# Later load of x's second pair and reordered row sums in a gated feed-forward layer with quantised down projection

**Profiler page.** One profiled execution on the slowest core, in us unless ns is written; L12 is line 12 of the kernel. 1 busy time (PEld: TensorE's weight loads), 2 busy tenths in 40 slices (PEclk: granted clock), 3 DMA queues, 4 the chain that ended last, 5 costly groups with the idle time before them and its releaser, 6 DMA issues.

```text
span 1508.8 us, 30635 instructions
## 1 busy us (share of the span) xinstructions
PE 1456.6 (97%) x12164; PEld 1198.3 (79%) x12164; DVE 1000.3 (66%) x1349; ACT 708.1 (47%) x1158; POOL 330.1 (22%) x388
## 2 busy tenths in 40 slices
PE   6887999999999999999999999999999999999997
PEld 4776887878788787878878788887878878787883
DVE  6777875666667575766657667656666757676566
ACT  6777653535445353544435345343544535354342
POOL 3674121222211122221121212112221112222000
PEclk9999999999999999999999999999999999999999
DMA  5587777656565765557566565655556576555623
GB/s 152 188 259 238 217 184 206 186 147 186 156 214 185 195 192 148 179 160 221 166 182 178 152 216 156 196 185 148 185 155 215 185 198 194 144 180 166 192 106 84
DMA packets 175540, 271.42 MB, mean 180 GB/s; under 512 B 125248, under 2 KB 125824, under 8 KB 158400
## 3 DMA queue, kind: packets, MB, share of 16 engines
q1 hardware_dynamic: 174816, 269.39, 59.7%
q10 hardware_dynamic: 608, 0.30, 0.1%
HBM read 212.63 MB, written 27.39 MB: 159 GB/s over the span
## 4 chain that ended last, share of the span: by engine, by line
issue 66%; POOL 16%; PE 14%; DVE 1%; DMA 1%; ACT 1%; SPq 0%; POOLq 0%; DVEq 0%
PE banks L1250 11%; POOL xs L532 3%; PE banks L1391 3%; POOL ssum L524 2%; POOL ssum L526 2%; POOL ssum L516 1%; POOL rstd L483 1%; POOL xs L522 1%; POOL stage L490 1%; POOL ssum L517 1%; POOL tmpw L497 1%; POOL tmpw L507 1%; POOL stage L501 1%; POOL tmpw L504 1%; POOL xs L519 1%
## 5 line engine op out<-in xcount | busy, mean ns | idle before, releaser
L1250 PE MATMUL banks<-hT,wwin 128*128 128x256 f16 x7680 | 868.2, 273 | 29.1 <-DMA wwin<-ws_scratch 12.7
L1250 PEld LDWEIGHTS banks<-hT,wwin 128*128 128x128 f16 x7680 | 750.5, 98 | 124.2 <-DMA wwin<-ws_scratch 15.6
L1250 PE MATMUL banks<-hT,wres 128*128 128x256 f16 x3072 | 357.4, 273 | 2.2 <-DVE wres L892 2.0
L1250 PEld LDWEIGHTS banks<-hT,wres 128*128 128x128 f16 x3072 | 300.5, 98 | 40.3 <-DVE hT L1045 2.3
L913 DVE TENSOR_TENSOR tcd<-banks,tcd 128x512 f32<-128x512 f32 x128 | 88.5, 691 | 230.9 <-PE banks L1250 230.9
L1391 PE MATMUL banks<-tern,q 128*128 128x512 bf16 x960 | 214.5, 379 | 0.0
L943 DVE TENSOR_TENSOR runmax<-tcd,runmax 128x1024 f32<-128x1024 f32 x112 | 141.1, 1260 | 101.2 <-ACT tcd L657 101.2
L631 ACT COPY ta<-banks 128x512 f32<-128x512 f32 x128 | 75.0, 586 | 216.3 <-PE banks L1250 216.3
L1391 PEld LDWEIGHTS banks<-tern,q 128*128 128x128 bf16 x960 | 93.8, 98 | 103.5
L666 ACT ACTIVATE tcd<-tcd,unscale 128x512 f32<-128x512 f32 x128 | 92.5, 723 | 134.1 <-DVE tcd L913 132.7
L952 DVE TENSOR_TENSOR h<-h,banks 128x1024 f32<-128x1024 f32 x128 | 154.7, 1210 | 0.0
(11 more groups left out here) (120 smaller groups left out, 856.3 us busy)
## 6 DMA issues: line engine op xcount, KB each, us to landing
wwin<-ws_scratch SPq DMA_DIRECT2D x120, 1280.0 KB, 5.7
xres<-in_x_dram SPq DMA_DIRECT2D x68, 256.0 KB, 7.0
out_dram<-xres SPq DMA_DIRECT2D x128, 128.0 KB, 2.4
xin<-in_x_dram SPq DMA_DIRECT2D x60, 256.0 KB, 4.0
ws_scratch<-wwin SPq DMA_DIRECT2D x8, 1280.0 KB, 6.3
stage<-in_L_cond_up_w_dram SPq DMA_DIRECT2D x16, 512.0 KB, 4.7
sc<-scale_scratch SPq DMA_DIRECT2D x60, 128.0 KB, 3.8
q<-in_L_cond_down_w_dram SPq DMA_DIRECT2D x2, 1024.0 KB, 7.8
```

Source lines behind the costliest of these rows:

```text
L1250: last = pe.matmul(ps[:, jj * TH:(jj + 1) * TH], wtile(u, w, w_part, jj, k), hT[:, par, a, a_part, k, :], start=fresh and first, stop=jj = ...
```

**Timings so far.**

| | before |
|---|---|
| time, median of 3 runs | 1501.91 us |
| the profiled execution's own time | 1510.98 us |
| its span in the profile | 1508.8 us |
| mean granted TensorE clock | 0.996 |
| TensorE (PE) busy | 1456.6 us, 97% |
| VectorE (DVE) busy | 1000.3 us, 66% |
| ScalarE (ACT) busy | 708.1 us, 47% |
| GpSimd (POOL) busy | 330.1 us, 22% |
| load of streamed weights, 1280 KB, issue to landing | 5.7 us (median) |

**Task.**

```python
scale = cond @ norm_w.T + 1.0
ms = jnp.mean(x * x, axis=-1, keepdims=True)
h = x * (scale[:, None, :] * jax.lax.rsqrt(ms + EPS))
u = h @ up_w.T
val, gate = jnp.split(u, 2, axis=-1)
h = val * jax.nn.gelu(gate, approximate=False)
hq = act_quant(h)          # 8-bit steps, one scale per token
wq = weight_quant(down_w)  # -1, 0 or 1 times one scale
y = hq @ wq.T
return y + x
```

**Modification.** Three things move. The load of x's second pair (rows and scale rows) in groups 2 to 14 goes from the end of unit 4 of the loading program to unit 5, behind unit 5's weight load. The residual rows of the group before are loaded one pair in unit 1 and one in unit 2, where both stood in unit 1. In the preparation of group 0, ScalarE takes the row sums of the first unit's weights before it waits for the second pair's reciprocal root and scales that pair.

```diff
-            def load_residual(g):
-                for p in range(2):
-                    load_rows(xres[:, p, :, :], g, p, xres_loaded[p])
+            def load_residual(g, p):
+                load_rows(xres[:, p, :, :], g, p, xres_loaded[p])
...
                 for u in range(NU):
                     if more or u < NU - 1:
                         load_weights(n + u, u)
-                    if u == 1:
+                    if u in (1, 2):
                         sp.wait_ge(stored, 128 * g - 128)
-                        load_residual(g - 1)
+                        load_residual(g - 1, u - 1)
                     if more:
                         if u in (3, 7):
                             turn_first(g + 1, u // 4, par)
                         if u == 4:
                             turn_sums(g + 1, 0, par)
+                        if u == 5:
                             load_x(g + 1, 1)
...
                 for half in range(2):
                     square(2 * p + half, 2 * p + half, xres[:, p, half, :])
+                if p == 1:
+                    sum_rows(0, 0)
+                    sum_rows(0, 1)
                 act.wait_ge(rstd_ready, 2 * p + 2)
                 for half in range(2):
                     w = xres[:, p, half, :]
                     at = 2 * p + half
                     act.activation(w, w, ACT.Copy, scale=rstd[:, at:at + 1]).then_inc(xn_ready, 1)
-            sum_rows(0, 0)
-            sum_rows(0, 1)
```

More of the change, by code:

```diff
@@ L435, in _ @@
                 if u == 2:
-                    load_residual(0)
+                    load_residual(0, 0)
+                    load_residual(0, 1)
                 if u == 3:
@@ L459, in _ @@
             sp.wait_ge(stored, 128 * (G - 1))
-            load_residual(G - 1)
+            load_residual(G - 1, 0)
+            load_residual(G - 1, 1)
             store_group(G - 1)
```

**Estimate beforehand.** TensorE was taken to bound the steady groups, busy 97% of the span. Terms of 9.8 + 3.4 + 1 = 14 us when profiled, taken as 8 us, gave 1494 us, 8 times in 10 between 1486.5 and 1501.5.

**After the run.** The kernel needs nearly the same time, 0.48% less.

The kernel got faster by half a per cent: a median of 1495.17 us after the change (14 runs, 1492.94 to 1498.00) against 1501.67 us before (14 runs, 1496.16 to 1504.81). The ratio is 0.9952, with a 95% interval of 0.9939 to 0.9964, so about 6.5 us.

The account below looks back on a forecast made before the run.

Parts of the forecast that it names:

- these waits sit at unit 6, behind the load of x, and end when it moves: Groups 2 to 14, unit 6: TensorE's waits for streamed weights should end, 9.8 us of the 12.7 us in 8 waits.
- the load starts 3 us earlier and behind less data: Unit 5's weight load, put first in the queue, starts about 3 us earlier, as long as the longest wait, 3.0 us.
- 9.8 us of waits and 3.4 us of lower clock go: TensorE in groups 2 to 14: 9.8 us of weight waits end, and two following lower-clock stretches, 1.7 us each, go too.
- The step from 14 to 8 us: Whole kernel: 14 us gained in the profiled run, taken as 8 us because unprofiled waits may be shorter.
- the row sums bring 1 us: At the start, row sums fill ScalarE's 1.42 us idle before scaling x's second pair; estimated gain 1 us.
- splitting the residual load does nothing: Residual load: splitting it should have no effect, as its rows are needed only at the end of the group.
- The slower side: x 1.5 us late for ScalarE's copy in 13 groups: 19 us lost, about 1510 us; chance of slower 0.08.

**Why the prediction was right, and where it was off.**

The prediction was 1494 us, faster, between 1486.5 and 1501.5, and the kernel takes 1495.17 us: 6.5 us less than before, where 8 were forecast. The main cause of the outcome is the place of the weight load in the queue: with the load of x's second pair moved behind it and nothing else changed, the kernel took 1495.71 us against 1502.96 us, ratio 0.9947 (0.9927 to 0.9967), and TensorE's waits for streamed weights after 230 us went from 9.8 and 7.3 us, in two profiles of the kernel before, to none.

*That these waits sit at unit 6, behind the load of x, and end when it moves.* Right. After the change TensorE is busy for 1180.00 of the 1180 us between 215 and 1395 us.

*That the load starts 3 us earlier and behind less data.* The first half is what the change brings: the load is issued 1.8 us into unit 5, in place of 4.8. So in one group, read closely, it has 10.0 us until TensorE reads it (814.79 to 824.79), where before it had 7.2 (825.94 to 833.12, where the wait of 0.67 us began). The second half has to be read with care. The load landed no faster after the change, 7.1 us in the median against 7.1 and 6.8 in two profiles before; only its longest times fell, from 9.9 and 9.7 to 8.3 us. The rows of x right behind it account for little of that: in the run where they followed it at once too, but it was issued at its old place in the unit, with only 16-byte rows ahead, it landed in 6.1 us in the median, 0.4 us more than with almost no bytes of x near it. Another difference is the transposing DMA ahead of it. In the same group it was issued at 812.83 after the change and landed at 817.1, so the load was issued while it ran; before, it landed at 825.3, just ahead of the load's issue at 825.94. What share it has was not tested. The change wins by the earlier issue. But with the old order and the old, late issue, and only 16 bytes of each row of x and of the scale ahead, the load landed in 5.7 us and the kernel took 1496.09 us against 1501.99, the same gain. So the waits came of both together, the late issue and the bytes ahead of it, and taking either away ended them: issued 4.8 us into the unit, the load had about 7.2 us, and with 768 KB of x and scale rows ahead it landed in 5.6 to 9.9.

The Trainium skill, page "DMA: Bandwidth & Descriptors", section "Queues, rings and completion order", says that a DMA engine consumes the descriptors of one ring in the order of the ring. The runs agree: bytes put ahead in the same queue lengthen the landing of what stands behind, 6.8 and 7.1 us in the median against 5.7 without them.

*That 9.8 us of waits and 3.4 us of lower clock go, in the profiled run.* Right for that run. Between the profiled execution of before (1510.98 us) and that of after (1495.57 us) the stretch from the first down projection to the end shrank from 1283.97 to 1269.22 us, 14.75 us, about what these two terms sum to (13.2 us) and 1.5 us more. The lower clock was priced rightly: behind the waits of 2.01 and 2.81 us a block of 60 matmuls took 8.39 us, where it takes 6.72 without. Most of the 1.5 us is what a wait costs beyond its length: in a second profile of before the group with a wait of 2.62 us took 90.84 us in place of 88.05, and that with 1.17 us took 89.39, each about 0.2 us more than the wait. But that first execution of before was an unlucky one. The second one, of 1503.14 us, had 7.3 us of waits and no lower clock in these groups, and its stretch was 1277.54 us, 8.3 us above that of after. The step from 14 to 8 us for an ordinary run was about the right size, but no row gave the 8: 14 less the 9 us by which that run stood above the median would have been 5, and 6.5 was measured, so its closeness is in part luck. Its reason was loose too: the waits are not shorter for want of a profile, they change from one execution to the next with the landing of one load.

*That the row sums bring 1 us.* The mechanism is right in the trace, and the first product starts 1.73 us earlier (21.54 in place of 23.27 us). In the time this term is not seen: with the row sums moved alone the kernel took 1502.25 us against 1502.96, ratio 0.9993 (0.9976 to 1.0009). The start of group 0's down projection, some 224 us into the run, does not show it either. With the sums moved it came at 225.02 us (the sums alone), 224.18 (the whole change) and 222.26 (four small loads added to it); without, at 224.83 and 223.46 (the kernel before, twice), 224.44 (the load of x moved alone) and 225.41 (few bytes of x). The two sets spread by 2.8 and 2.0 us. The clock does not tell them apart: the first 160 us hold stretches of 20 us at a granted clock of 0.83 to 0.92 in profiles of both kinds (60 to 80 us: 0.92 with the sums moved alone, 0.91 with the load moved alone). Where the 1.7 us go is left open.

*That splitting the residual load does nothing.* It was not tried alone. Without it and without the row sums the kernel is as fast as with both, so no effect of it can be seen.

*The slower side: x, now behind 1280 KB of weights, too late for its squares on ScalarE and so for a copy that TensorE waits for.* It did not come about, and it was close. After the change x landed 10.5 to 12.3 us into unit 5 in the 13 groups, and its squares begin 12.1 us into it. When four loads of 16-byte rows were put ahead of the weight load and x so landed about 2 us later, the kernel took 1508.37 us, 0.35% slower than before, with a wait of TensorE for ScalarE's copy in all 13 groups, 12.2 us together. The prediction had priced this at 19 us of loss from x 1.5 us too late for the copy in each group. With these small loads ScalarE waited 17.6 us for x, 1.35 us a group in the mean, and TensorE 12.2 us, 0.94 a group: some of the lateness was taken up before the copy.

**What to carry to other kernels.**

A shared queue is an order of deadlines: put the transfer that the bottleneck engine needs first ahead of those with slack, and then ask which of the others has become the tightest, as x's rows have here, with 1.6 us to spare at most and in one group none. A wait that shows in some groups and not in others is a landing time that straddles its deadline, so one profile prices it badly; profile the kernel a second time before you count on such a sum. An engine's idle time filled at the start is worth something only if the stage behind it ends earlier too.

**What the runs showed of the hardware.**

The same weight load, at the same place in the same program, landed between 5.6 and 9.9 us after its issue in one kernel. What sets this spread was not tested; with almost no bytes of x ahead or right behind, 12 of 13 landed within 6.0 us.

A wait does not always cost clock. Waits of 2.01 and 2.81 us were followed by stretches of 9 us at a mean granted clock of 0.81, but a wait of 2.95 us in the same execution, and one of 2.62 us in another, were followed by 1.00. The three waits of the first execution of before, and the window behind the first:

```profile
209.10 6.72 PE L1250 MATMUL banks<-hT,wwin 128*128 128x256 f16 x60 [2.95 <-DMA wwin<-ws_scratch]
...
743.23 8.39 PE L1250 MATMUL banks<-hT,wwin 128*128 128x256 f16 x60 [2.01 <-DMA wwin<-ws_scratch]
...
1012.86 8.39 PE L1250 MATMUL banks<-hT,wwin 128*128 128x256 f16 x60 [2.81 <-DMA wwin<-ws_scratch]
```

```profile
209.00:218.00 9.00, 8.90 (x82) 7.98 (x83) 5.25 (x8) 3.71 (x8) 1.09 (x3) 1.00 0.68 103
```

The Trainium skill, page "TensorE: Matmul & The Clock Gate", Part 1, describes a gate that passes fewer clock pulses according to how busy the engine has been; these rows agree that idle time can be followed by a lower clock, and they show that the length of the wait alone does not decide it.
